# Queries and keys scaled to unit length on POOL, layer-norm weights folded into the gated matrix and bias, and two PSUM banks in turn for the gated chunks

### What is the reference?

```python
def l2norm(t):
    return t / jnp.clip(jnp.linalg.norm(t, axis=-1, keepdims=True), 1e-12)
...
def _layer(x, wqkv, qs, ksc, wo, lg, lb, w1, b1, w2, b2):
    b, n, _ = x.shape
    h = shift_token(x)
    qkv = h @ wqkv
    q, k, v = jnp.split(qkv, 3, axis=-1)
    to_heads = lambda t: t.reshape(b, n, HEADS, DIM_HEAD).transpose(0, 2, 1, 3)
    q, k, v = (to_heads(q), to_heads(k), to_heads(v))
    q = l2norm(q) * qs
    k = l2norm(k) * ksc
    q, k = rotary_xpos(q, k)
    o = local_attention(q, k, v)
    o = o.transpose(0, 2, 1, 3).reshape(b, n, INNER)
    x = x + o @ wo
    h = shift_token(x)
    mu = h.mean(-1, keepdims=True)
    var = h.var(-1, keepdims=True)
    h = (h - mu) / jnp.sqrt(var + 1e-05) * lg + lb
    h = h @ w1 + b1
    a, g = jnp.split(h, 2, axis=-1)
    h = a * jax.nn.gelu(g, approximate=False)
    x = x + h @ w2 + b2
    return x
```

### What was edited?

The reciprocal lengths are kept in one buffer in place of a ring of three. POOL multiplies each of the four tiles of queries and keys of a batch (128x512) by them, behind the sum of the rotary terms; VectorE's product for keys and its product for the exponentials' bias are gone, and the exponentials take the row maximum itself as their bias. In the gated network, gain is multiplied into the first matrix when its two parts are made, and offset goes through the matrix once per layer (six matmuls of one column) and is added to the bias; the normed tile is copied once out of PSUM and its rest taken from PSUM. Chunks 0 to 4 use bank 7 for the second up-product and for the output, and bank 5 for all else. The step lists of all engines are new (their diff is left out: all of their text is replaced).

```diff
@@ -949,15 +949,13 @@
...
-        self.length2, self.length2_held = (sb(n, [P, 4, LHEADS]) for n in ("length2", "length2_held"))
-        self.rlength = [sb(f"rlength{i}", [P, 4, LHEADS]) for i in range(T_RING)]
+        self.length2, self.length2_held, self.rlength = (sb(n, [P, 4, LHEADS]) for n in ("length2", "length2_held", "rlength"))
-        self.minus_max = [sb(f"minus_max{i}", [P, 2, 2]) for i in range(2)]
-        self.bias = [sb(f"bias{i}", [P, 2, 2]) for i in range(PAIRS)]
+        self.minus_max = [sb(f"minus_max{i}", [P, 2, 2]) for i in range(PAIRS)]
...
@@ -1013,10 +1011,6 @@
         return x[:, SEQ * (m % BATCH):SEQ * (m % BATCH + 1)]
 
 
-    def of_queries(self, m, pair):
-
-        return self.rlength[m % T_RING][:, 0:4:2, 2 * pair:2 * pair + 2].rearrange("p t e -> p e t")
-
     def load_tables(self, sp):
         sp.wait_ge(*self.region_free)
         w = self.weights[0]
@@ -1082,10 +1076,7 @@
             which = use % 2
             if m == 0 and use == 0:
                 pe.wait_ge(*self.turn_free)
-            if which:
-                pe.wait_ge(self.scaled_k, 2 * m + 2)
-            else:
-                pe.wait_ge(self.added, 8 * m + 6)
+            pe.wait_ge((self.scaled_q, self.scaled_k)[which], 2 * m + 2)
             self.misc_bank.take(pe, (self.qk_taken, 4 * m + use + 1))
             for p in range(2):
                 for tile in range(2):
@@ -1238,21 +1229,12 @@
             nc.vector.tensor_reduce(self.length2[:, use, :], self.squares[use % 2][:, :].rearrange("p (h d) -> p h d", d=LHD),
                                     AX.X, ALU.add).then_inc(self.length_done, 1)
 
-        def to_unit(m, tile):
-            dve.wait_ge(self.rlength_done, 4 * m + 2 * tile + 2)
-            dve.wait_ge(self.added, 8 * m + 4 * tile + 4)
-            x = self.qk[m % 2][:, 2 * tile + 1, :].rearrange("p (h d) -> p h d", d=LHD)
-            r = self.rlength[m % T_RING][:, 2 * tile + 1, :].rearrange("p (h d) -> p h d", d=1).to_broadcast([P, LHEADS, LHD])
-            nc.vector.tensor_tensor(x, x, r, ALU.mult).then_inc(self.scaled_k, 1)
-
         for m in self.batches(layer):
             for step in range(PREP_STEPS):
                 if step == 0:
                     split_shifted(m)
                 if 1 <= step <= 4:
                     take_qk(m, step - 1)
-                if step in (7, 8):
-                    to_unit(m, step - 7)
                 yield
 
     def score_vector(self, dve, layer):
@@ -1261,15 +1243,10 @@
 
         for m in self.batches(layer):
             for pair in range(PAIRS):
+                at_least(dve, self.exp_done, PAIRS * (m - 1) + pair + 1)
                 dve.wait_ge(self.scored, PAIRS * m + pair + 1)
-                at_least(dve, self.bias_made, PAIRS * m + pair - 1)
-                minus_max = self.minus_max[pair % 2][:, :, :]
-                nc.vector.tensor_reduce(minus_max, self.scores.rearrange("p e (t k) -> p e t k", t=2),
+                nc.vector.tensor_reduce(self.minus_max[pair][:, :, :], self.scores.rearrange("p e (t k) -> p e t k", t=2),
                                         AX.X, ALU.max, negate=True).then_inc(self.max_found, 1)
-                at_least(dve, self.exp_done, PAIRS * (m - 1) + pair + 1)
-                dve.wait_ge(self.max_found, PAIRS * m + pair + 1)
-                dve.wait_ge(self.rlength_done, 4 * m + 3)
-                nc.vector.tensor_tensor(self.bias[pair][:, :, :], minus_max, self.of_queries(m, pair), ALU.mult).then_inc(self.bias_made, 1)
                 yield
 
     def vector(self, dve, layer):
@@ -1360,14 +1337,13 @@
 
         for m in self.batches(layer):
             for pair in range(PAIRS):
-                act.wait_ge(self.bias_made, PAIRS * m + pair + 1)
+                act.wait_ge(self.max_found, PAIRS * m + pair + 1)
                 at_least(act, self.prob_turned, PAIRS * m + pair - PROB_Q_RING + 1)
                 for e in range(2):
                     for tile in range(2):
                         exp = nc.scalar.activation(self.prob_q[pair % PROB_Q_RING][:, e, tile, :],
                                                    self.scores[:, e, P * tile:P * tile + P], ACT.Exp,
-                                                   bias=self.bias[pair][:, e, tile:tile + 1],
-                                                   scale=self.of_queries(m, pair)[:, e, tile:tile + 1])
+                                                   bias=self.minus_max[pair][:, e, tile:tile + 1])
                 exp.then_inc(self.exp_done, 1)
                 yield
@@ -1418,21 +1394,28 @@
 
         def invert_length(m, use):
 
-            at_least(pool, self.exp_done, PAIRS * (m - T_RING + 1))
-            at_least(pool, self.scaled_k, 2 * (m - T_RING + 1))
+            at_least(pool, (self.scaled_q, self.scaled_k)[use % 2], 2 * (m - 1) + use // 2 + 1)
             pool.wait_ge(self.length_done, 4 * m + use + 1)
             at_least(pool, self.rlength_done, 4 * (m - 1) + use + 1)
             nc.gpsimd.tensor_scalar(self.length2_held[:, use, :], self.length2[:, use, :], SQ_FLOOR, None,
                                     ALU.max).then_inc(self.held, 1)
             pool.wait_ge(self.held, 4 * m + use + 1)
-            nc.gpsimd.tensor_tensor(self.rlength[m % T_RING][:, use, :], self.length2_held[:, use, :],
+            nc.gpsimd.tensor_tensor(self.rlength[:, use, :], self.length2_held[:, use, :],
                                     self.consts["minus_half"][:, 0:LHEADS], ALU.pow).then_inc(self.rlength_done, 1)
+
+        def to_unit(m, use):
+            pool.wait_ge(self.rlength_done, 4 * m + use + 1)
+            pool.wait_ge(self.added, 8 * m + 2 * use + 2)
+            x = self.qk[m % 2][:, use, :].rearrange("p (h d) -> p h d", d=LHD)
+            r = self.rlength[:, use, :].rearrange("p (h d) -> p h d", d=1).to_broadcast([P, LHEADS, LHD])
+            nc.gpsimd.tensor_tensor(x, x, r, ALU.mult).then_inc((self.scaled_q, self.scaled_k)[use % 2], 1)
 
         for m in self.batches(layer):
             for step in range(PREP_STEPS):
                 if 1 <= step <= 4:
                     add_terms(m, step - 1)
                     invert_length(m, step - 1)
+                    to_unit(m, step - 1)
                 if step == 7 and m == RING - 2:
 
                     pool.wait_ge(*self.late_free)
@@ -1446,11 +1429,11 @@
 
 GATED = 341
 
-GATED_BANKS = {0: (5, 5, 5, 5, 5, 5, 5),
-               1: (5, 5, 5, 5, 5, 5, 5),
-               2: (5, 5, 5, 5, 5, 5, 5),
-               3: (5, 5, 5, 5, 5, 5, 5),
-               4: (5, 5, 5, 5, 5, 5, 5),
+GATED_BANKS = {0: (5, 5, 5, 7, 5, 7, 5),
+               1: (5, 5, 5, 7, 5, 7, 5),
+               2: (5, 5, 5, 7, 5, 7, 5),
+               3: (5, 5, 5, 7, 5, 7, 5),
+               4: (5, 5, 5, 7, 5, 7, 5),
                5: (7, 7, 7, 6, 7, 6, 7),
                6: (5, 5, 5, 7, 5, 7, 5),
                7: (6, 6, 6, 0, 6, 0, 6)}
@@ -1542,6 +1526,14 @@
         if place == 0:
             yield
 
+            pe.wait_ge(self.w_in, 16 * self.N_LOADS * 2)
+            at_t.take(pe, (self.weights_split, self.N_SPLIT * (layer + 1)))
+            for e in range(2):
+                for m in range(GB):
+                    mm = nc.tensor.matmul(at_t.all[:, GB * e + m:GB * e + m + 1], self.w1[layer][:, e, m, :],
+                                          self.gain_offset[layer][:, 1:2], start=True, stop=True)
+            mm.then_inc(self.offset_done, 1)
+
 
         pe.wait_ge(self.shifted_in, 16 * 2 * (c + 1))
@@ -1553,7 +1545,7 @@
         yield
 
         pe.wait_ge(self.ln.z_ready, self.TILES * (c + 1))
-        at_z.take(pe, (self.normed_ready, c + 1))
+        at_z.take(pe, (self.normed_split, c + 1))
         for t in range(self.TILES):
             mm = nc.tensor.transpose(at_z.halves[1][:, P * t:P * t + P], self.ln.z[:, t, :], ident)
         mm.then_inc(self.zt_done, 1)
@@ -1561,7 +1553,7 @@
         yield
 
         pe.wait_ge(self.normed_split, c + 1)
-        pe.wait_ge(self.weights_split, 2 * (layer + 1))
+        pe.wait_ge(self.weights_split, self.N_SPLIT * (layer + 1))
         for m in range(GB):
             at_up[m].take(pe, (self.hid_whole, GB * c + m + 1))
             for to, e in ((at_up[m].halves[1], 1), (at_up[m].halves[0], 0)):
@@ -1599,7 +1591,8 @@
         layer, place = c // BATCH, c % BATCH
         if place == 0:
             act.wait_ge(self.w_in, 16 * self.N_LOADS * 2)
-            nc.scalar.copy(self.w1_parts[layer][:, 0], self.w1[layer][:, :, :, :]).then_inc(self.weights_hi, 1)
+            nc.scalar.activation(self.w1_parts[layer][:, 0], self.w1[layer][:, :, :, :], ACT.Identity,
+                                 scale=self.gain_offset[layer][:, 0:1]).then_inc(self.weights_hi, 1)
             nc.scalar.copy(self.w2_parts[layer][:, 0], self.w2[layer][:, :, :]).then_inc(self.weights_hi, 1)
             yield
@@ -1607,7 +1600,7 @@
             act.wait_ge(self.up_done, GB * c + m + 1)
             at_least(act, self.hid_whole, GB * c + m - 1)
```

(38 more changed lines are left out.)

### What did one profiled run look like?

How to read it: one execution, slowest core, us unless ns; L and a number is a source line. 1 busy time by engine, 2 the same in 40 slices (tenths; PEclk the granted TensorE clock), 3 DMA queues, 4 the chain that set the end, 5 groups by cost and what they waited for, 6 DMA issues and landing times. The chain is left out here.

```text
span 469.1 us, 10216 instructions; the slowest of 8 cores (465.4 to 469.8 us)
## 1 busy us (share of the span) xinstructions
PE 381.2 (81%) x3624; PEld 260.0 (55%) x3624; DVE 333.4 (71%) x750; ACT 295.7 (63%) x601; POOL 194.6 (41%) x291
## 2 busy tenths in 40 slices
PE   3587777899956997937799978888989999989663
PEld 2324333467834666413344556767767777768553
DVE  6388998763136444557897978989979898966554
ACT  1246566774225342736677778888988989988632
POOL 1877731110011022202267667682848395921120
PEclk9999999999979999768999999999999999999986
DMA  7823120000002002442001033100020101010000
GB/s 175 250 69 62 48 71 3 3 2 1 0 1 66 5 15 58 133 109 62 15 3 23 5 91 104 36 2 13 2 59 2 36 3 37 1 36 13 13 22 22
DMA packets 26707, 19.61 MB, mean 42 GB/s; under 512 B 4225, under 2 KB 23298, under 8 KB 26658
## 3 DMA queue, kind: packets, MB, share of 16 engines
q1 hardware_dynamic: 26658, 18.97, 16.2%
HBM read 8.54 MB, written 0.52 MB: 19 GB/s over the span
## 5 line engine op out<-in xcount | busy, mean ns | idle before, releaser
L588 DVE TENSOR_REDUCE attention_row_max<-psum 128x2 f32<-128x512 f32 x128 | 81.3, 683 | 27.7 <-PE psum L490 26.8
L619 ACT ACTIVATE attention_prob<-psum 128x512 f32<-128x512 f32 x128 | 69.9, 595 | 27.7 <-PE psum L495 27.0
L490 PE MATMUL psum<-attention_k_stack,attention_q_stack 64*128 64x256 bf16 x256 | 46.7, 298 | 23.2 <-DVE attention_row_max L588 12.7
L1416 POOL TENSOR_TENSOR local_qk<-local_terms 128x256 f32<-128x256 f32 x64 | 47.4, 761 | 20.9 <-DVE local_terms L1235 20.6
L1428 POOL TENSOR_TENSOR local_rlength<-local_length_held,base_minus_half 128x8 f32<-128x8 f32 x32 | 53.9, 1685 | 2.7
L1367 ACT ACTIVATE local_prob_q<-psum,local_bias,local_rlength 128x128 f32<-128x128 f32 x128 | 48.3, 463 | 5.9 <-DVE local_bias L1272 5.4
L85 PE MATMUL psum<-network_hid,network_h_parts 128*128 128x512 f32 x192 | 46.7, 397 | 0.0
L490 PEld LDWEIGHTS psum<-attention_k_stack,attention_q_stack 64*128 64x128 bf16 x256 | 15.8, 97 | 55.8 <-DVE attention_row_max L588 35.2
L85 PE MATMUL psum<-local_w_qkv_parts,local_shifted_parts 128*128 128x512 f32 x144 | 45.0, 424 | 1.4 <-DVE local_shifted_parts L90 0.9
L495 PE MATMUL psum<-attention_q_stack,attention_k_stack 64*128 64x256 bf16 x256 | 43.2, 283 | 0.8 <-ACT attention_prob L619 0.7
L1235 DVE TENSOR_TENSOR local_terms<-psum,local_rotary 128x512 f32<-128x512 f32 x64 | 40.9, 681 | 0.5 <-ACT local_squares L1322 0.5
(11 more groups left out here) (189 smaller groups left out, 935.4 us busy)
## 6 DMA issues: line engine op xcount, KB each, us to landing
attention_q_stack<-attention_qk_part SPq DMA_DIRECT2D x48, 64.0 KB, 2.1
attention_k_stack<-attention_qk_part SPq DMA_DIRECT2D x48, 64.0 KB, 2.1
local_v_middle<-local_v SPq DMA_DIRECT2D x12, 132.0 KB, 2.4
local_w_qkv<-in_local_w_qkv SPq DMA_DIRECT2D x2, 768.0 KB, 9.5
network_whole<-in_ffn_h SPq DMA_DIRECT2D x1, 1024.0 KB, 9.6
network_hid<-in_ffn_h SPq DMA_DIRECT2D x1, 1024.0 KB, 11.9
gated_w<-in_gated_w SPq DMA_DIRECT2D x2, 384.0 KB, 3.9
local_v_middle<-local_late_v SPq DMA_DIRECT2D x4, 132.0 KB, 2.3
```

What stands on the lines that cost most here:

```text
L490: return nc.tensor.matmul(self.scores_q[e][:, qt, :], q[first:first + GROUP_ROWS, u, P * qt:P * qt + P], k[first:first + GROUP_ROWS, u, :] ...
L588: nc.vector.tensor_reduce(self.row_max[(n + 1) % 2][:, :, 2 * u + e], self.scores_q[e], AX.X, ALU.max).then_inc(self.max_found, 1)
L619: nc.scalar.activation(self.prob[u % 4][:, e, :, :], self.scores_k[e], ACT.Exp, scale=float(HD) ** -0.5).then_inc(self.exp_done, 1)
L1416: nc.gpsimd.tensor_tensor(to[:, :, e, :], own[:, :, e, :], other[:, :, 1 - e, :], ALU.add).then_inc(self.added, 1)
```

### What were the times without the change?

| what | us |
|---|---|
| median of 3 runs | 474.79 (472.42 to 484.42) |
| the profiled execution, its own time | 471.71 |
| span of the profiled execution on its 8 cores | 465.4 to 469.8 |
| TensorE matmul busy on the profiled core | 381.2 (81%) |
| VectorE busy | 333.4 (71%) |
| ScalarE busy | 295.7 (63%) |
| POOL busy | 194.6 (41%) |
| granted TensorE clock, mean of a core | 0.954 to 0.968 |

### Faster or slower?

New time over old: 0.994, so faster.

| | before | after |
|---|---|---|
| median, us | 473.35 (10 runs) | 470.19 (10 runs) |
| ratio, 95% interval | | 0.994 [0.992, 0.9961] |
| the profiled execution, its own time | 471.71 | 471.31 |
| span on the 8 cores | 465.4 to 469.8 | 462.6 to 469.5 |

What follows compares the result with a forecast made beforehand. It took TensorE as the nearest limit, with 16 us of gaps in 174 us; 6 to 8 us given back less 4 to 5 us for POOL, net 2 to 3 us off 474.8, gave 472 us, range 463 to 483.

Steps and rivals of the forecast that it cites:

- What bounds the stage: Local attention's 174 us stage: TensorE nearest its limit, busy 157.9 us with 16 us of gaps; VectorE, ScalarE, POOL share the rest.
- POOL's price: 32 added 128x512 products on POOL: 37 to 42 us of work, longer bursts taking 4 to 5 us of time.
- The strongest case for slower: POOL paces the second layer's four batches, each 5 us later: about 487 us; slower by over 2% had chance 0.20.
- The batch: One batch of local attention costs POOL 14 us before the change and about 19 us after.
- The relief: In TensorE's gaps, shorter waits for VectorE, ScalarE and banks give back 6 to 8 us.
- The ScalarE term: ScalarE loses 8 writes of the normed tile at 0.60 us, 4.8 us of work.
- VectorE's term: VectorE loses 16 key scalings (11.3 us) and 32 bias products (5.9 us), together 17 us; each pair's chain about 0.2 us shorter.
- The banks: Gated up-products idle 4.5 us for a bank; two banks give back perhaps 2 to 3 us.
- the net of 2 to 3 us: Whole kernel: relief less POOL's longer bursts makes it 2 to 3 us faster than 474.8.
- The 474.8 us it started from: Time of the kernel before the change, from which the forecast subtracted its net gain.
- either way: The new schedule of all engines can make the kernel faster or slower; no size given.

### Why was the prediction right, and which of its terms were off?

**The main cause.** The kernel is 3 us faster because scaling the queries and keys on POOL takes work away from the two engines in the loop of scores, maxima and exponentials, and this pays more than POOL's longer chain costs. Three runs on the changed kernel's own step lists show the parts. With VectorE's operations put back (the product between maximum and exponential, and 16 key-sized products) it took 482.57 us, 12 us more; that is probably more than their removal is worth, since beside POOL's products they took 22.3 us in place of the 17.6 us removed. With nothing but the scale operand put back into the exponentials it took 475.22 us, 4.4 us more. Either of the two alone is more than the whole gain. Without POOL's products (so with unscaled queries and keys) it took 465.26 us, 5 us less. The parts add up to 11 us and not to 3. Two things that the traces show bear on the difference, without closing it: the operations put back on VectorE are 4.7 us longer than those removed, and the local attention starts 2.9 us later than before. The rest was not traced; each part was undone on lists arranged for the changed kernel, and lists made for other work have other slack.

**What bounds the stage: right.** The prediction said that TensorE is nearest to its limit, with 16 us of gaps in 174 us, and VectorE and ScalarE close behind. After the change TensorE had 14.6 us of gaps in the same window, and 11.6 us with POOL's products left out. That VectorE is close too is shown by the run with its operations put back: the time from the first exponential to the last went from 165.5 to 177.2 us, though a lower granted clock in the stage (0.96 against 1.00) is part of that.

**POOL's price: right in time, too high in work.** The prediction put 37 to 42 us on POOL and 4 to 5 us on the clock. Measured were 34.0 us (1.06 us for each 128x512 product) and 5 us. POOL was to stand at 156 to 161 us in the 174 us from 237 to 411 us, and stood at 145.0 us: besides the smaller size of a product, only 30 of the 32 ran in that window. The strongest case for slower, that POOL would pace the second layer and give 487 us, did not come. The new code came close to it without its own lists, though: with the step lists and the bank plan of before, the new code took 488.08 us, and POOL's part of the chain that ended last was 18% of the span, against 6% with its own lists and banks. The forecast had no term for what the new lists are worth to POOL. POOL's timeline for the last batch after the change, and the start of the batch ahead of it (start, us, instruction, and idle time before it):

```profile
376.71 1.42 POOL L1392 TENSOR_TENSOR local_qk<-local_terms 128x256 f32<-128x256 f32 x2 [2.10 <-DVE local_terms L1226]
...
393.55 1.04 POOL L1411 TENSOR_TENSOR local_qk<-local_qk,local_rlength 128x512 f32<-128x512 f32 x1
395.98 0.20 POOL L120 TENSOR_TENSOR gated_var_eps<-gated_mean_var,base_eps 128x2 f32<-128x2 f32 x1 [1.39 <-DVE gated_mean_var L115]
396.25 0.70 POOL L123 TENSOR_TENSOR gated_rstd<-gated_var_eps,base_minus_half 128x2 f32<-128x2 f32 x1
399.20 1.43 POOL L1392 TENSOR_TENSOR local_qk<-local_terms 128x256 f32<-128x256 f32 x2 [2.25 <-DVE local_terms L1226]
400.59 0.24 POOL L1400 TENSOR_SCALAR local_length_held<-local_length 128x8 f32<-128x8 f32 x1
400.92 1.67 POOL L1403 TENSOR_TENSOR local_rlength<-local_length_held,base_minus_half 128x8 f32<-128x8 f32 x1
402.67 1.04 POOL L1411 TENSOR_TENSOR local_qk<-local_qk,local_rlength 128x512 f32<-128x512 f32 x1
...
412.58 0.99 POOL L1715 TENSOR_TENSOR gated_sum_sb<-local_x1T,base_xT 128x256 f32<-128x256 f32 x1
...
417.18 1.04 POOL L1411 TENSOR_TENSOR local_qk<-local_qk,local_rlength 128x512 f32<-128x512 f32 x1
```

The batch takes POOL from 399.20 to 418.22, of which 1.0 us is a sum of the gated network; without it the batch takes 18 us, where the prediction had 19. It begins 22.5 us after the batch ahead of it (376.71), and POOL waits 2.25 us for VectorE's terms first. So POOL is nearly full in these two batches, and does not set their pace.

**The relief: its direction right, a term missing.** The prediction gave 6 to 8 us back from VectorE, ScalarE and banks. It counted 17 us of VectorE and 4.8 us of ScalarE, and missed that the exponential gets shorter when its scale is no longer read from memory: 463 to 375 ns, 11.5 us over 128 of them, worth 4.4 us by itself. The ScalarE term that it did count, the fold of gain and offset, is worth 0 ± 1.4 us here: with the fold undone the kernel took 470.34 us. (Between two kernels with the old local attention on the new step lists, 501.5 us without the fold and 498.37 us with it, it was worth 3 us.) VectorE's term can't be priced: with the operations back the kernel was 12 us slower, more than the whole 6 to 8, but they were also longer than the ones removed. The removal did not all reach VectorE's busy sum either: 17.6 us of operations went, and POOL's products made those that stayed 5.0 us longer, a term that the prediction did not have. The banks can't be told apart from the lists; the idle time before the gated up-products fell from 4.5 to 2.5 us, within the 2 to 3 us forecast. So the net of 2 to 3 us came out by larger parts on both sides of it than the sum had, and that they left just 3 us is luck. The 474.8 us it started from was high as well: it was the median of three executions, and that of ten is 473.35 us.

**The step lists: left as "either way", and larger than that.** With the old lists and the old bank plan the new code took 488.08 us, 2.8% slower than before the change. The old code on the new lists and banks took 501.5 us, though part of that is a stand of VectorE that the misplaced steps make (14.4 us of idle time in 4 waits). So the gain belongs to code and lists together; the lists alone are no cause of it. Of the distance of both kernels a part is matmul time at a lower granted clock (0.93 to 0.94 in the mean, against 0.96): matmuls took 395.4 and 394.8 us, against 387.2 us after the change.

**What stays open.** In the profile after the change the first batch of local attention begins 2.9 us later than in that of before (229.3 to 232.2 us, means of the cores), which hides half of what the stage gains. All variants begin between 231.6 and 232.8 us, also the one with the old lists and the one with the old code, so neither alone explains it. The granted clock between 138 and 230 us was 0.905 before and 0.879 after (mean of the cores), each in a single execution; whether that is the reason was not tried. No run has the new lists with the old bank plan, so the share of the banks is open. And no lists were made anew for the old code, so it is not known how much of the 3 us lists of equal quality would give it.

### What carries over to other kernels?

Where several engines are each over 80% busy in one stage, price every engine's share of a moved operation, the form of the instructions that stay included: here the operand that vanished from the exponential was worth more than the net gain. Work moved to an engine with slack isn't free: 34 us on POOL cost 5 us of time. An operation put back beside other work is not the operation that was removed: here it took 22.3 us in place of 17.6. And with fixed step lists, a change of code can be judged only with lists made for it: by its old lists this gain would have looked like a loss of 3%.

### What did the runs show of the hardware that was not expected?

**An operand in memory costs the activation about 88 ns.** The same 128x128 exponential took 463 ns with bias and scale as operands of one value a partition, 375 ns with the bias alone, and 463 ns again when a column of ones was given as scale. The Trainium skill, "ScalarE: Activation LUTs", section "What ACT_TABLE_LOAD costs", says that each such operand adds about 93 ns to an activation. The trace agrees, with 88 ns.

**VectorE's operations on two SBUF inputs get longer when POOL is busier.** VectorE runs the same 704 instructions after the change with and without the products on POOL, but is busy for 325.0 and 317.7 us on the profiled cores, 323.6 and 318.6 us in the mean of all eight. The rests of the shifted tile show it (minimum/median/maximum ns, start of the first and last), first after the change, then without POOL's products:

```profile
L90 DVE TENSOR_TENSOR local_shifted_parts<-local_x1T,local_shifted_parts x8: 406/421/1217, 326.9 to 393.2; 64x256 fp32r<-64x256 f32 x4, 64x255 fp32r<-64x255 f32 x4
```

```profile
L90 DVE TENSOR_TENSOR local_shifted_parts<-local_x1T,local_shifted_parts x8: 404/419/422, 323.0 to 386.9; 64x256 fp32r<-64x256 f32 x4, 64x255 fp32r<-64x255 f32 x4
```

The median is the same, and the longest goes from 422 to 1217 ns, 0.8 us more, less than one product of POOL (1.06 us). Operations that read PSUM did not stretch (the row maxima took 676 to 692 ns). Small operations stretch as well: the 128x4 product that was put back beside POOL's products took 164 ns in the median and 926 ns at most. The Trainium skill, "SBUF — State Buffer", section "SBUF: two separate sides", says that a VectorE operation with two SBUF inputs and a POOL operation that reads SBUF take the shared ports in turn, whoever comes second waiting for the whole of the other. By that rule these are waits behind POOL's products, and the trace agrees: both stretches, of 0.8 us each, stay below one product's length. Part of what POOL's products cost is thus paid on VectorE; how much of the 5 us of time that is, no run tells.
